# Matmuls on zeros ahead of the first products, three mixing halves on VectorE, and half of a scaling on VectorE, in a macaron layer on eight cores

**Profiler page.** How to read it: one execution, slowest core, us unless ns; L and a number is a source line. 1 busy time by engine, 2 the same in 40 slices (tenths; PEclk the granted TensorE clock), 3 DMA queues, 4 the chain that set the end, 5 groups by cost and what they waited for, 6 DMA issues and landing times.

```text
span 195.3 us, 3021 instructions; the slowest of 8 cores (189.1 to 195.3 us)
## 1 busy us (share of the span) xinstructions
PE 179.7 (92%) x880; PEld 137.5 (70%) x889; DVE 129.7 (66%) x330; ACT 149.8 (77%) x455; POOL 71.6 (37%) x125
## 2 busy tenths in 40 slices
PE   3999899999899999999999999699998999999970
PEld 2565467686676778888887888578766688677850
DVE  1245947553687938918879489799685967068295
ACT  2512399996998879999989999954678985689960
POOL 8200008200219153369773925050500152006850
PEclk9999999999999999999999999999999999999997
DMA  5991000483000000000000000000000000000001
GB/s 135 268 261 42 0 5 4 112 214 107 0 3 2 2 0 0 5 0 0 0 0 2 3 0 0 3 0 2 0 0 0 3 0 2 0 0 3 27 27 55
DMA packets 6552, 6.28 MB, mean 32 GB/s; under 512 B 947, under 2 KB 6407, under 8 KB 6536
## 3 DMA queue, kind: packets, MB, share of 16 engines
q1 hardware_dynamic: 6432, 6.08, 11.2%
q0 software_dynamic: 96, 0.01, 0.1%
q10 hardware_dynamic: 8, 0.00, 0.0%
HBM read 5.54 MB, written 0.52 MB: 31 GB/s over the span
## 4 chain that ended last, share of the span: by engine, by line
PE 45%; ACT 20%; DVE 12%; issue 10%; DMA 4%; POOL 4%; SPq 3%; DVEq 0%; ACTq 0%; POOLq 0%
PE bank L331 14%; PE bank L284 9%; PE bank L577 6%; DMA x<-in_x 4%; PE bank L314 3%; PE bank L856 3%; PE bank L252 3%; ACT junk L505 3%; ACT hT L525 2%; PE bank L604 2%; PE bank L854 2%; SPq L981 2%; ACT junk L497 2%; DVE x L462 1%; DVE phi L655 1%
## 5 line engine op out<-in xcount | busy, mean ns | idle before, releaser
L284 PE MATMUL bank<-w,xT 128*128 128x260 f32 (+2 forms) x144 | 45.4, 457 | 1.9 <-ACT xT L483 0.9
L331 PE MATMUL bank<-w,hT 128*128 128x256 f32 x192 | 45.4, 379 | 0.5
L331 PEld LDWEIGHTS bank<-w,hT 128*128 128x128 f32 x192 | 36.5, 190 | 6.4 <-issue 1.0
L284 PEld LDWEIGHTS bank<-w,xT 128*128 128x128 f32 x144 | 26.0, 190 | 14.3 <-issue 8.4
L252 PE MATMUL bank<-zeros 128*128 128x256 bf16 x174 | 22.9, 293 | 3.2 <-POOL zeros L1010 3.2
L525 ACT ACTIVATE hT<-bank,cols 128x256 f32<-128x256 f32 x48 | 23.8, 572 | 2.4 <-PE bank L314 2.3
L252 PEld LDWEIGHTS bank<-zeros 128*128 128x128 bf16 x174 | 18.3, 105 | 7.3 <-POOL zeros L1010 3.2
L505 ACT ACTIVATE junk<-bank 128x256 bf16<-128x256 f32 x48 | 18.1, 389 | 6.6 <-PE bank L284 6.6
L428 DVE TENSOR_TENSOR shared<-bank,g2b 128x512 f32<-128x512 f32 x24 | 16.5, 687 | 9.4 <-ACT junk L497 9.3
L497 ACT ACTIVATE junk<-bank 128x256 bf16<-128x256 f32 x48 | 17.9, 383 | 2.9 <-PE bank L331 2.7
L411 DVE TENSOR_SCALAR shared<-bank,r_a 128x256 f32<-128x256 f32 x24 | 10.5, 479 | 7.9 <-ACT r_a L471 7.9
(11 more groups left out here) (171 smaller groups left out, 346.9 us busy)
## 6 DMA issues: line engine op xcount, KB each, us to landing
w<-in_L_ffn_W SPq DMA_DIRECT2D x8, 256.0 KB, 5.0
x<-in_x SPq DMA_DIRECT2D x4, 256.0 KB, 7.0
g2b<-in_L_ffn_g SPq DMA_DIRECT2D x1, 512.0 KB, 8.4
out_x<-x SPq DMA_DIRECT2D x4, 128.0 KB, 1.8
w_ar<-in_L_attn_wa SPq DMA_DIRECT2D x1, 256.0 KB, 3.7
w_ai<-in_L_attn_wa SPq DMA_DIRECT2D x1, 256.0 KB, 3.8
w_k<-in_L_attn_wk SPq DMA_DIRECT2D x1, 256.0 KB, 5.5
w_v<-in_L_attn_wv SPq DMA_DIRECT2D x1, 256.0 KB, 6.4
```

The costliest lines, as they stand in the source:

```text
L284: m = pe.matmul(bank_of("l1", r, n)[:, 0:end - first], xT[r % 2][:, tok], w1[:, k, first:end], start=k == 0, stop=k == KT - 1, skip_group_ ...
L331: m = pe.matmul(bank[:, (e % 2) * D:(e % 2 + 1) * D], hT[r % 2][:, e, tok], w2[:, h, e * D:(e + 1) * D], start=False, stop=e % 2 == 1 and ...
```

**Old kernel.**

| | before |
|---|---|
| time, median of 3 runs | 196.88 us (196.53 to 197.35) |
| the profiled execution's own time | 197.0 us |
| its span, slowest core (core 2) | 195.3 us |
| spans of the eight cores | 189.1 to 195.3 us |
| TensorE busy | 179.7 us (92%) |
| ScalarE busy | 149.8 us (77%) |
| VectorE busy | 129.7 us (66%) |
| GpSimd busy | 71.6 us (37%) |
| matmuls on zeros | 174 of 880 |
| chain of waits, by engine | PE 45%, ACT 20%, DVE 12%, issue 10%, DMA 4% |

**Computes.**

```python
def ffn(x):                          # xf: tokens x 256
    gate_scores = xf @ gate_W + gate_b
    topk_scores, topk_idx = jax.lax.top_k(gate_scores, 2)
    weights = softmax(topk_scores)
    h = relu(layernorm(xf @ w1 + b1, g1, be1))      # for each expert
    all_out = layernorm(h @ w2 + b2, g2, be2)
    return sum(weights * all_out[topk_idx]) + xf

def attn(x):
    xn = x / sqrt(sum(x * x) + EPS) * gamma * sqrt(256)
    q, k, v, a, g = xn @ wq, xn @ wk, xn @ wv, xn @ wa, xn @ wg
    a = sigmoid(abs(a)) * exp(i * angle(a))
    y = associative_scan(a, k * v)                  # along the tokens
    return (q * real(y) * silu(g)) @ wo

x = x + 0.5 * ffn(layernorm(x))
x = x + attn(layernorm(x))
x = x + 0.5 * ffn(layernorm(x))
```

**Change tried.** The tile of zeros is set first on GpSimd, and TensorE waits for that one alone and then runs 32 matmuls on it where it ran 13; the 14 that stood ahead of the third weight sums are gone, and 5 stand ahead of layer one. The scaling of experts 0 and 1 moves for token half 0 from ScalarE to VectorE in all six runs (norm0). Three mixing halves (run 2, both; run 3, half 0) move from GpSimd to VectorE. The table of PSUM banks is another, and the lists of TensorE, ScalarE and VectorE stand in another order with other waits. ScalarE's list has 13 table loads, 14 before; matmuls on zeros later in TensorE's list are 138, 147 before. The diff is cut to its core:

```diff
@@ -305,7 +305,8 @@
 
         def h_transpose(pe, r, e):
             if e == 0:
-                pe.wait_ge(S["norm01"], 4 * (r + 1))
+                pe.wait_ge(S["norm0"], 2 * (r + 1))
+                pe.wait_ge(S["norm01"], 2 * (r + 1))
             if e == 2:
                 pe.wait_ge(S["norm23"], 4 * (r + 1))
             bank = bank_of("h", r, e)
@@ -411,6 +412,13 @@
                 dve.tensor_scalar(hn[r % 2][:, j, e * D:(e + 1) * D], bank_of("l1", r, 3 * j + t)[:, 0:D],
                                   r_a[:, e:e + 1], None, ALU.mult).then_inc(S["norm23"], 1)
 
+        def norm0(dve, r):
+            dve.wait_ge(S["rstd"], 4 * r + 2)
+            after(dve, S["tr"], 4 * (r - 1))
+            for e in range(2):
+                dve.tensor_scalar(hn[r % 2][:, 0, e * D:(e + 1) * D], bank_of("l1", r, 2)[:, e * D:(e + 1) * D],
+                                  r_a[:, e:e + 1], None, ALU.mult).then_inc(S["norm0"], 1)
+
         def shift_add(dve, r):
             dve.wait_ge(S["rmm"], r + 1)
             dve.wait_ge(S["base"], r + 1)
@@ -509,8 +517,11 @@
             run = 2 * r + j
             act.wait_ge(S["sq"], run * E + E)
             after(act, S["norm23"], run * 2)
+            after(act, S["norm0"], 2 * (r + j))
             rsqrt(act, r_a[:], ssq_a[:], ln_a[:], 1.0 / D, S["rstd"], run * 2)
             act.wait_ge(S["rstd"], run * 2 + 2)
+            if j == 0:
+                return
             for e in range(2):
                 act.activation(hn[r % 2][:, j, e * D:(e + 1) * D], bank_of("l1", r, 3 * j + 2)[:, e * D:(e + 1) * D],
                                ACT.Copy, scale=r_a[:, e:e + 1]).then_inc(S["norm01"], 1)
@@ -990,6 +1001,7 @@
 
         @block.gpsimd
         def _(pool):
+            pool.memset(zeros[:], 0.0).then_inc(consts, 1)
             pool.memset(ident[:], 0.0).then_inc(consts, 1)
             pool.memset(lower[:], 1.0).then_inc(consts, 1)
             pool.memset(ones[:], 1.0).then_inc(consts, 1)
             pool.memset(wT[:], 0.0).then_inc(consts, 1)
...
             pool.affine_select(out=lower[:], in_=lower[:], compare_op=ALU.is_gt, fill=0.0, base=0, pattern=[[0, 2], [1, E], [-1, E]], channel_multiplier=0).then_inc(consts, 1)
-            pool.memset(zeros[:], 0.0).then_inc(consts, 1)
-            pool.wait_ge(consts, 10)
+            pool.wait_ge(consts, 11)
             pool.affine_select(out=ident16[:], in_=ident16[:], compare_op=ALU.not_equal, fill=1.0, base=0, pattern=[[-1, P]], channel_multiplier=1).then_inc(consts, 1)
             pool.memset(bias[:], 0.0).then_inc(bias_split, 1)
             pool.dma_start(rows[0:8, :], g1.rearrange('e (k p) -> (e k) p', p=P)).then_inc(rows_loaded, 16)
@@ -1020,14 +1031,11 @@
             mix_on_pool(pool, 0, 0)
             split_weights(pool, 2)
             mix_on_pool(pool, 1, 0)
+            denominator(pool, 0)
             split_weights(pool, 3)
-            denominator(pool, 0)
-            mix_on_pool(pool, 2, 0)
-            mix_on_pool(pool, 2, 1)
+            turn_back(pool, 0)
             norm2(pool, 1)
-            turn_back(pool, 0)
             denominator(pool, 1)
-            mix_on_pool(pool, 3, 0)
             norm2(pool, 2)
             turn_back(pool, 1)
             turn_back(pool, 2)
@@ -1041,169 +1049,167 @@
 
         @block.tensor
         def _(pe):
-            pe.wait_ge(consts, 16)
-            warm(pe, 0, 13)
+            pe.wait_ge(consts, 1)
+            warm(pe, 0, 32)
             first_sums(pe, 0)
             first_sums(pe, 1)
+            first_sums(pe, 2)
             x_transpose(pe, 0)
-            warm(pe, 1, 14)
-            first_sums(pe, 2)
-            pe.wait_ge(w1_ready[1], 2)
+            rows_transpose(pe)
+            warm(pe, 2, 5)
             layer1(pe, 0, 0)
             layer1(pe, 0, 1)
             layer1(pe, 0, 2)
             layer1(pe, 0, 3)
+            pe.wait_ge(cols_ok, 1)
+            layer1(pe, 0, 4)
             x_transpose(pe, 1)
-            layer1(pe, 0, 4)
             layer1(pe, 0, 5)
             layer1(pe, 1, 0)
-            rows_transpose(pe)
             pe.wait_ge(S["norm23"], 1)
             layer1(pe, 1, 1)
             pe.wait_ge(S["norm23"], 2)
             layer1(pe, 1, 2)
+            h_transpose(pe, 0, 0)
+            layer1(pe, 1, 3)
             pe.wait_ge(S["norm23"], 3)
-            layer1(pe, 1, 3)
-            h_transpose(pe, 0, 0)
-            pe.wait_ge(S["norm23"], 4)
+            h_transpose(pe, 0, 1)
+            h_transpose(pe, 0, 2)
             layer1(pe, 1, 4)
-            pe.wait_ge(cols_ok, 1)
-            h_transpose(pe, 0, 1)
+            pe.wait_ge(S["norm23"], 6)
+            x_transpose(pe, 2)
+            pe.wait_ge(S["relu"], 2)
             layer1(pe, 1, 5)
-            pe.wait_ge(S["relu"], 4)
-            h_transpose(pe, 0, 2)
-            x_transpose(pe, 2)
-            pe.wait_ge(S["norm01"], 6)
+            pe.wait_ge(S["xT"], 3)
             layer2(pe, 0, 0)
-            pe.wait_ge(S["norm23"], 6)
+            pe.wait_ge(S["norm0"], 4)
...
-            pe.wait_ge(A["k"], 2)
-            project_v(pe, 1)
-            pe.wait_ge(A["flip"], 2)
-            weights_transpose(pe, 3)
-            pe.wait_ge(A["im"], 2)
+            z_transpose(pe, 2)
             layer2(pe, 3, 3)
-            z_transpose(pe, 2)
-            shift(pe, 3)
-            warm(pe, 0, 8)
             project_ai(pe, 2)
-            pe.wait_ge(S["radd"], 4)
             project_ar(pe, 2)
             pe.wait_ge(S["zfree"], 16)
+            project_v(pe, 1)
+            project_g(pe, 2)
+            pe.wait_ge(A["kv"], 2)
+            project_v(pe, 2)
             project_k(pe, 2)
-            project_v(pe, 2)
+            warm(pe, 0, 48)
+            z_transpose(pe, 3)
             project_q(pe, 2)
-            project_g(pe, 2)
-            warm(pe, 7, 45)
-            z_transpose(pe, 3)
+            warm(pe, 0, 12)
+            pe.wait_ge(A["gate"], 1)
+            project_ar(pe, 3)
+            pe.wait_ge(A["kv"], 3)
+            project_ai(pe, 3)
+            project_g(pe, 3)
+            warm(pe, 7, 48)
+            out_product(pe, 2)
+            pe.wait_ge(A["xadd"], 1)
             project_k(pe, 3)
-            warm(pe, 7, 18)
-            pe.wait_ge(A["gate"], 1)
-            project_ai(pe, 3)
+            warm(pe, 7, 9)
+            x_transpose(pe, 4)
+            project_q(pe, 3)
             project_v(pe, 3)
-            pe.wait_ge(A["k"], 4)
-            project_ar(pe, 3)
-            warm(pe, 7, 38)
-            out_product(pe, 2)
-            project_g(pe, 3)
-            warm(pe, 7, 18)
-            x_transpose(pe, 4)
             layer1(pe, 4, 0)
             layer1(pe, 4, 1)
             layer1(pe, 4, 2)
             layer1(pe, 4, 3)
-            pe.wait_ge(A["gate"], 2)
             layer1(pe, 4, 4)
-            project_q(pe, 3)
             layer1(pe, 4, 5)
-            warm(pe, 1, 20)
+            pe.wait_ge(A["kv"], 4)
...
             squares_z(act, 3, 1)
             act.preload_act_table_set("natural_log_exp_and_others")
             scale_t(act, 2)
+            squares_ar(act, 1)
+            copy_k(act, 1)
+            squares_z(act, 3, 2)
+            z_copy(act, 2)
+            rstd_z(act, 3, 0)
+            squares_ai(act, 1)
+            squares_z(act, 3, 3)
+            rstd_z(act, 3, 1)
+            squares_ai(act, 2)
             magnitude(act, 1)
-            weights_copy(act, 3)
-            squares_z(act, 3, 2)
-            rstd_z(act, 3, 0)
-            squares_z(act, 3, 3)
-            z_copy(act, 2)
+            squares_ar(act, 2)
             invert(act, 1)
-            rstd_z(act, 3, 1)
+            magnitude(act, 2)
+            invert(act, 2)
             act.preload_act_table_set("sigmoid_and_others")
             arctan(act, 1)
-            squares_ai(act, 2)
-            squares_ar(act, 2)
             act.preload_act_table_set("natural_log_exp_and_others")
-            magnitude(act, 2)
-            copy_k(act, 2)
-            act.preload_act_table_set("silu_and_others")
-            sincos(act, 1)
-            act.preload_act_table_set("natural_log_exp_and_others")
-            invert(act, 2)
             scale_t(act, 3)
             act.preload_act_table_set("sigmoid_and_others")
             arctan(act, 2)
             decay(act, 1)
+            act.preload_act_table_set("silu_and_others")
+            sincos(act, 1)
             z_copy(act, 3)
+            silu(act, 2)
+            copy_k(act, 2)
+            sincos(act, 2)
+            act.preload_act_table_set("sigmoid_and_others")
             decay(act, 2)
-            act.preload_act_table_set("silu_and_others")
-            sincos(act, 2)
-            silu(act, 2)
-            copy_k(act, 3)
             squares_ar(act, 3)
             squares_ai(act, 3)
             act.preload_act_table_set("natural_log_exp_and_others")
...
-            scale_z(dve, 2, 0)
+            scale_z(dve, 2, 3)
+            mix_weights(dve, 2, 0)
```

(256 more changed lines are left out.)

171 lines of the change are left out of this document (66 added, 105 removed), and 22 rows, old and new, of the table AT.

**Estimate beforehand.** TensorE and ScalarE together bound it until about 120 us, then a ScalarE-VectorE chain. 196.9 - 2.4 (ScalarE) - 1.3 (start) - 1.0 (last two runs) + 1.0 (VectorE) = 193.2 us, between 189.5 and 197.0.

**Outcome.** The kernel now needs 1.4% less time.

| | before | after |
|---|---|---|
| time, ratio | 1 | 0.9863 (95% 0.9830 to 0.9896) |
| the profiled execution's own time | 197.0 us | 194.23 us |
| its span, slowest core | 195.3 us (core 2) | 192.5 us (core 3) |
| TensorE busy | 179.7 us | 179.1 us |
| ScalarE busy | 149.8 us | 145.9 us |

Beside 12 runs of the kernel before with a median of 196.85 us, the ratio makes 194.15 us, 2.7 us less.

What follows compares the result with a forecast made beforehand.

Steps and rivals of the forecast that it cites:

- TensorE is nearly full up to 120 us and passes a gain on: Until about 120 us TensorE and ScalarE bind together; TensorE, busy 19.01 of 20 us, lets about half of ScalarE's loss through.
- The start is worth 1.3 us: Start of TensorE's list: last weight sums no longer behind fourteen matmuls, so layer one's third tile starts 1.3 us earlier.
- ScalarE sheds 5.1 us up to the scans, of which 2.4 pass: Before the scans: ScalarE loses 3.8 us of scaling and a 1.28 us table load; 2.4 us reach the time.
- VectorE returns 1 us for its added mixing: In the scans, VectorE is already full; 12 added mixing steps of 574 ns, 6.9 us, give back about 1 us.
- The last two runs give 0.5 us each: Last two runs: a pair of scalings serial with the layer norm leaves ScalarE, gaining 0.5 us in each.
- The way to the other side: Scans of blocks 0 to 2: 4.6 us of VectorE's mixing in their chain, no start gain, 198.1 us; slower had 0.16.

**Why the prediction was right, and which of its terms were not.**

Forecast were 193.2 us in a range of 189.5 to 197.0; measured is a ratio of 0.9863, or 194.15 us. **The main cause of the gain is the start: a row of 32 matmuls on zeros, begun at 1.18 us, brings TensorE to its full rate before the first weight sums, and layer one's third tile starts 4.36 us earlier. Put alone into the kernel before, the start made it 193.96 us beside 197.22, a ratio of 0.9833, so no less than the whole change gives.** On the slowest core the rest of the change gives 2.2 us up to the scans and loses 4.0 to a lower TensorE clock.

- *TensorE is nearly full up to 120 us and passes a gain on.* Right: after the change it is busy all 20 us of each of the four stretches from 20 to 100 us, and 8.86 of the 10 from 110 on. With the start alone the slowest core's third tile came 2.74 us earlier and its output product 2.36.
- *The start is worth 1.3 us.* This term was mis-sized: 4.4 on the slowest core. The order of the work was seen, but the weight sums were priced at their old durations. Four instructions of the first sum took 2.10 us before and take 1.15 now. In the changed kernel with 13 matmuls on zeros at the start in place of 32 they took 2.10 again, the third sum 3.78 instead of 1.98, and the output product came 3.5 us later. The profile's granted clock reads 1.00 from the start of the kernel before, over the slow sums too, so only the durations tell. The gain is not whole on every core: on five of eight the third sum of the changed kernel took 3.45 to 3.78 us, on core 6 with a granted clock of 0.50. The trace of the kernel before held the answer: its core 0 had the four in 1.15 us, its third tile at 17.29, and a span of 189.1 us, beside 193.6 to 195.3 of the others.
- *ScalarE sheds 5.1 us up to the scans, of which 2.4 pass.* With the scaling back on ScalarE the stretch from the third tile to block 3's transpose was 1.85 us longer, for four pairs of 0.94. So half of the scaling passed, as said, 1.85 us and not 2.4, for the table load was not saved: 14 loads ran as before, one of them ahead of the first weight means, where the list of calls shows none.
- *VectorE returns 1 us for its added mixing.* In the new order of the lists the sign was wrong. A mixing step has a median of 485 ns, not 574, and with the three halves back on GpSimd the kernel took 198.89 us, about 4.3 us more than the changed one, with ScalarE waiting 5.14 us for the sum of squares behind a half. That order was written around the moved halves, so this is what they are worth in it, and not a term that adds to the others; the whole stretch gained 2.2 us. What they would be worth in the old order, no run shows.
- *The last two runs give 0.5 us each.* They gave 2.8 - 2.63 = 0.2 in all. The scaling's share was sized well for run 4: with it back on ScalarE the stretch up to the transposes of the scaled tiles was 14.15 us and not 13.57. But the q and v projections of block 3 now stand between run 4's first transpose and its first layer-one tile, 146.76 - 142.87 = 3.89 us where it was 1.60, and the same stretch was 158.67 - 145.50 = 13.17 us in the kernel before, so the new order takes 1.0 us and more than the gain.
- *Nothing was said of the clock behind the scans.* On the slowest core the output product starts 6.59 us earlier, but the 48 matmuls on zeros ahead of it run out 3.30 us before it, and the granted clock goes to 0.50 until past 142 us. With 76 matmuls on zeros there the clock stayed at 1.00 on four cores, which ended at 187.9 to 189.4 us, not 189.9 to 192.5; the whole kernel took 201.03 us then, with the other four cores at a clock of 0.81 from about 125 us on, so the gain is shown for cores and not for the kernel. With the like wait cut into the kernel before (10 matmuls on zeros instead of 38), it took 198.70 us beside 196.75, ratio 1.0078. In the measured execution the loss is worth less to the kernel than to the core: cores 5 and 6 lost nothing there and still ended at 191.2 and 191.9 us, for their start was slow.

So that the time came out near the forecast is in part luck. On the slowest core the terms were 4.4 (start) + 2.2 (up to the output product) - 4.0 (clock) + 0.2 (last two runs) = 2.8 us, and the forecast had 1.3 + (2.4 - 1.0) + 1.0 = 3.7: a start 3.1 us better and a clock loss of 4.0 us that had no term nearly cancel. The way to the other side, 4.6 us of VectorE's mixing in the chain of the scans, did not show: with the three halves off VectorE the output product started 6.9 us later, not earlier.

**What to carry to other kernels.**

Price early TensorE work at the durations of its own rows, and compare the cores: where one core runs the same instructions in half the time, the rest have that to gain, and a row of matmuls on zeros long enough to reach the first real work is a cheap way to it. When a stretch ahead of a row of filler matmuls gets faster, look at the wait behind the row, since filler sized for the old schedule leaves a hole, and here a wait of 3.30 us cost a core up to 4.0 us more behind it. Longer filler is no sure cure: it kept the clock at 1.00 on four cores, and the kernel as a whole was not faster. Work moved off an engine is worth what was queued behind it there, and not just its own time. Look at all cores before naming a loss: the slowest one here lost its time behind the scans, two others lost theirs at the start.

**What the runs showed of the hardware.**

- TensorE's rate at the start differs between cores and runs of one kernel: four instructions took 2.10 us on core 2 and 1.15 on core 0 in one execution of the kernel before. The Trainium skill, TensorE: Matmul & The Clock Gate, in its part on the clock gate, says that the array's default is the lower clock and that activity releases it, and that where this happens varies from run to run. These rows agree.
- The length of a standstill did not settle what the granted clock did. In 3.44 us without work it went from 1.00 to 0.50 on core 1 of the kernel before with 28 matmuls on zeros fewer, and in 3.45 us it stayed at 1.00 on core 2 of the same execution. In the changed kernel it was 0.50 from 12 us on on core 6, whose TensorE had waited 1.37 us for a load just before, and 1.00 behind a wait of 3.30 us on the same core at 136 us.
- A scan over kvb takes VectorE 0.73 us as a median, and each of the two from 121.91 on took 1.69 us in the changed kernel, with two GpSimd products running from 121.42 to 124.66. By tile, for that stretch of core 3 (durations min/median/max in ns):

```profile
L688 DVE TENSOR_TENSOR_SCAN kvc<-mag,state,kvc x2: 727/739/751, 120.6 to 121.3; 128x256 f32<-128x256 f32 x2
L688 DVE TENSOR_TENSOR_SCAN kvb<-mag,state,kvb x2: 1689/1692/1694, 121.9 to 123.5; 128x256 f32<-128x256 f32 x2
```

  The Trainium skill, GPSIMD Engine Reference, Specifications, says that the two engines share their interfaces to SBUF, with contention where a VectorE instruction has two SBUF inputs. The rows agree in that the slow scans overlap the products in time; but the scan over kvc from 121.3 on took 0.75 us, though the first product's row begins at 121.42, and no run here took the products away, so the cause is not shown.
